# Routing one slot behind x and a softmax per group, in a two-layer decoder with routed experts

### Which function is being tuned?

```python
x = x + _L0_xattn_ref(_layernorm(x, axis=-1), ctx_1024, ctx_1024, ...)
x = x + _L0_ffn_ref(_layernorm(x, axis=-1), L0_ffn_gate_w, ...)
...
# in _L0_ffn_ref (E = 16 experts):
logits = flat_x @ gate_w.T
scores = jax.nn.softmax(logits, axis=-1).T
topk_weight, topk_idx = jax.lax.top_k(scores, C)
...
# in _L1_ffn_ref (E = 8 experts):
router_logits = jnp.einsum('gth,he->gte', x.astype(jnp.float32), w_router.astype(jnp.float32))
router_probs = jax.nn.softmax(router_logits, axis=-1)
gate, idx = jax.lax.top_k(router_probs, K)
```

### What does the change do?

The routing steps stand at other slots: statistics at 41 to 43 with two rows of blocks per slot, normalisation on Pool at 44, transposes, eviction and the store of the rows at 46, logits at 50. In the cycle of eight slots the bank's order was T, Q, routing transposes, K, logits, V, projection; it becomes T, Q, logits, K, V, routing transposes, projection, and the waits are set to match. DVE reads the logits out of psum with a maximum and a subtraction (50), ACT takes the exponential (51), DVE sums, inverts and multiplies (52), all on one group's rows. The `softmax` function and its two calls are gone. The statistics tiles lose their second buffer, and the pipeline is two slots shorter.

```diff
-    last = 8 * (ALL - 1) + 54
+    last = 8 * (ALL - 1) + 52
...
-        stats = sb("stats", [P, 2, GB, 6], F32)
+        stats = sb("stats", [P, GB, 6], F32)
...
-        r_stats = sb("r_stats", [P, 2, GB, 6], F32)
+        r_stats = sb("r_stats", [P, GB, 6], F32)
...
+        r_top = sb("r_top", [P, 2, GB], F32)
+        r_top_done, r_exp_done, r_total_done, r_share_done = (sem(f"r_{x}_done") for x in ("top", "exp", "total", "share"))
+        probs_of = lambda t: router.logits[:, GB * t:GB * t + GB, :]
+        to_each = lambda ap: ap.rearrange("p (b e) -> p b e", e=1).to_broadcast([P, GB, router.n_exp])
...
# SyncE: store of the routing rows
-                    if (t := routed_at(s, 50)) is not None:
+                    if (t := routed_at(s, 46)) is not None:
...
# Pool: routing norm
-                    if (t := routed_at(s, 48)) is not None:
+                    if (t := routed_at(s, 44)) is not None:
...
# ACT
-                    if (t := routed_at(s, 50)) is not None:
+                    if (t := routed_at(s, 51)) is not None:
+
+                        act.wait_ge(logits_done, t + 1)
+                        nc.scalar.activation(probs_of(t), probs_of(t), ACT.Exp).then_inc(r_exp_done, 1)
+                    if (t := routed_at(s, 46)) is not None:
...
# DVE
+                    if (t := routed_at(s, 50)) is not None:
+
+                        dve.wait_ge(logits_made, t + 1)
+                        made = ps_a[:, 0:GB * router.n_exp].rearrange("p (b e) -> p b e", b=GB)
+                        nc.vector.tensor_reduce(r_top[:, 0], made, AX.X, ALU.max).then_inc(r_top_done, 1)
+                        dve.wait_ge(r_top_done, t + 1)
+                        nc.vector.tensor_tensor(probs_of(t), made, to_each(r_top[:, 0]), ALU.subtract).then_inc(logits_done, 1)
                     if (t := routed_at(s, 52)) is not None:
 
-                        dve.wait_ge(logits_made, t + 1)
-                        nc.vector.tensor_copy(router.logits[:, GB * t:GB * t + GB, :],
-                                              ps_a[:, 0:GB * router.n_exp].rearrange("p (b e) -> p b e", b=GB)).then_inc(logits_done, 1)
-                    if (t := routed_at(s, 47)) is not None:
+                        dve.wait_ge(r_exp_done, t + 1)
+                        if t >= 1:
+                            dve.wait_ge(r_share_done, 2 * t)
+                        nc.vector.tensor_reduce(r_top[:, 1], probs_of(t), AX.X, ALU.add).then_inc(r_total_done, 1)
+                        dve.wait_ge(r_total_done, t + 1)
+                        nc.vector.reciprocal(r_top[:, 1], r_top[:, 1]).then_inc(r_share_done, 1)
+                        dve.wait_ge(r_share_done, 2 * t + 1)
+                        nc.vector.tensor_tensor(probs_of(t), probs_of(t), to_each(r_top[:, 1]), ALU.mult).then_inc(r_share_done, 1)
+                    for r in range(GB):
+                        if (t := routed_at(s, 42 + r // 2)) is not None:
... (bn_aggr as before)
+                    if (t := routed_at(s, 43)) is not None:
... (variance step as before)
-                        if (t := routed_at(s, 42 + r)) is not None:
+                        if (t := routed_at(s, 41 + r // 2)) is not None:
... (bn_stats as before)
# PE: projection
+                        if (t := q - 1 - (ALL - NG)) >= 0:
+                            pe.wait_ge(r_hT_done, t + 1)
...
# PE: logits, in front of K
                     if (t := routed_at(s, 50)) is not None:
                         q = ALL - NG + t
 
-                        pe.wait_ge(r_h_done, t + 1)
+                        pe.wait_ge(r_hT_done, t + 1)
                         if q + 5 < ALL:
                             pe.wait_ge(q_copied, nth_plain(q + 5))
                         else:
                             pe.wait_ge(x_done, min(q + 2, ALL))
+                        for r in range(GB):
+                            ins = mm(ps_a[:, r * router.n_exp:(r + 1) * router.n_exp], hT_of(t)[:, r * P:(r + 1) * P],
+                                     router.weights[:], start=True, stop=True)
+                        ins.then_inc(logits_made, 1)
+                    if (t := routed_at(s, 46)) is not None:
+                        q = ALL - NG + t
+
+                        pe.wait_ge(r_h_done, t + 1)
+                        pe.wait_ge(v_done, min(q + 5, ALL))
+                        pe.wait_ge(x_done, q + 1)
+                        if t >= 1:
                             pe.wait_ge(logits_done, t)
                         for r in range(GB):
                             ins = nc.tensor.transpose(ps_a[:, r * P:(r + 1) * P], r_h[:, t % 2, r, :], c.ident[:])
                         ins.then_inc(r_hT_made, 1)
...
# PE: K, and V without its wait
                         if (t := q - 5 - (ALL - NG)) >= 0:
-                            pe.wait_ge(r_hT_done, t + 1)
+                            pe.wait_ge(logits_done, t + 1)
...
-                    softmax(nc, c, name, N_EXP0, logits)
...
-                    softmax(nc, c, name, N_EXP1, logits)
```

More of the change, by code:

```diff
@@ L624, in _ @@
                         nc.vector.tensor_tensor(x_of(q), x_of(q), four(ps_a[:]), ALU.add).then_inc(x_done, 1)
-                    if (t := routed_at(s, 52)) is not None:
-                        dve.wait_ge(logits_made, t + 1)
-                        nc.vector.tensor_copy(router.logits[:, GB * t:GB * t + GB, :],
-                                              ps_a[:, 0:GB * router.n_exp].rearrange("p (b e) -> p b e", b=GB)).then_inc(logits_done, 1)
-                    if (t := routed_at(s, 47)) is not None:
+                    if (t := routed_at(s, 50)) is not None:
[4 more added lines that the diff above has]
+                        nc.vector.tensor_tensor(probs_of(t), made, to_each(r_top[:, 0]), ALU.subtract).then_inc(logits_done, 1)
+                    if (t := routed_at(s, 52)) is not None:
+                        dve.wait_ge(r_exp_done, t + 1)
[8 more added lines that the diff above has]
+                        if (t := routed_at(s, 42 + r // 2)) is not None:
+                            dve.wait_ge(r_stats_done, GB * t + r + 1)
+                            if r == 0 and t >= 2:
+                                dve.wait_ge(r_h_done, t - 1)
+                            nc.vector.bn_aggr(r_mean_var[:, t % 2, r, :], r_stats[:, r, :]).then_inc(r_mv_done, 1)
+                    if (t := routed_at(s, 43)) is not None:
                         dve.wait_ge(r_mv_done, GB * (t + 1))
@@ L647, in _ @@
                                 dve.wait_ge(bo_done if of(q).biased else x_done, nth_biased(q) if of(q).biased else q + 1)
-                            nc.vector.bn_stats(r_stats[:, t % 2, r, :], c.x[:, GB * t + r, :]).then_inc(r_stats_done, 1)
+                            nc.vector.bn_stats(r_stats[:, r, :], c.x[:, GB * t + r, :]).then_inc(r_stats_done, 1)
                     if (q := group_at(s, 5)) is not None:
@@ L665, in _ @@
                                     dve.wait_ge(h_done_act, nth_causal(q - 2))
-                            nc.vector.bn_aggr(mean_var[:, q % 2, r, :], stats[:, q % 2, r, :]).then_inc(mv_done, 1)
+                            nc.vector.bn_aggr(mean_var[:, q % 2, r, :], stats[:, r, :]).then_inc(mv_done, 1)
                     for r in range(GB):
@@ L670, in _ @@
                                 x_ready(dve, q)
-                            nc.vector.bn_stats(stats[:, q % 2, r, :], c.x[:, GB * (q % NG) + r, :]).then_inc(stats_done, 1)
+                            nc.vector.bn_stats(stats[:, r, :], c.x[:, GB * (q % NG) + r, :]).then_inc(stats_done, 1)
                     if rel and 50 <= s < 68:
@@ L882, in _ @@
                         ins.then_inc(r_hT_made, 1)
-                    if (t := routed_at(s, 52)) is not None:
-                        q = ALL - NG + t
-                        pe.wait_ge(r_hT_done, t + 1)
[L887 to L892, removed]
                     if (q := group_at(s, K_AT)) is not None:
@@ L914, in _ @@
                         cross, nk = of(q).cross, of(q).nk
-                        if (t := q - 5 - (ALL - NG)) >= 0:
-                            pe.wait_ge(logits_done, t + 1)
                         if of(q).rope:
@@ L1022, in shape_constants @@
             "buckets": np.ascontiguousarray(np.concatenate([hot, hot[:, ::-1]], 1))}
[L1025 to L1051, removed]
 def store_probs(nc, sp, probs, table, n_exp, stored):
```

### Where does the old version spend its time?

One profiled execution on the slowest core, in us unless ns is written; L12 is line 12 of the kernel. 1 busy time (PEld: TensorE's weight loads), 2 busy tenths in 40 slices (PEclk: granted clock), 3 DMA queues, 4 the chain that ended last, 5 costly groups with the idle time before them and its releaser, 6 DMA issues. The chain is left out here.

```text
span 2187.7 us, 71030 instructions
## 1 busy us (share of the span) xinstructions
PE 1691.0 (77%) x29612; PEld 1111.4 (51%) x29614; DVE 1312.9 (60%) x2693; ACT 1163.5 (53%) x1630; POOL 1238.6 (57%) x1113
## 2 busy tenths in 40 slices
PE   4888888998958937877777628889988999998244
PEld 2555555666636824554444404545555566665133
DVE  2677765666527776866665425787774455554463
ACT  2677777777723425644444305656665666665032
POOL 4355444666534608888888745767775354452134
PEclk9899998999968968989888858999997999999557
DMA  5444443545411113333333344333433344443122
GB/s 167 137 139 144 146 140 113 152 146 153 144 55 29 39 49 88 69 70 68 70 69 57 37 99 140 118 102 118 128 112 114 102 139 139 140 138 103 40 73 38
DMA packets 225507, 225.66 MB, mean 103 GB/s; under 512 B 62336, under 2 KB 171696, under 8 KB 225200
## 3 DMA queue, kind: packets, MB, share of 16 engines
q1 hardware_dynamic: 199856, 201.62, 30.5%
q0 software_dynamic: 25344, 19.62, 6.5%
HBM read 143.12 MB, written 78.42 MB: 101 GB/s over the span
## 5 line engine op out<-in xcount | busy, mean ns | idle before, releaser
L474 ACT ACTIVATE A_probs<-A_ps_ring 128x1024 f32<-128x1024 f32 (+1 forms) x512 | 524.5, 1025 | 316.9 <-PE A_ps_ring L809 313.1
L597 DVE TENSOR_REDUCE A_row_max<-A_ps_ring 128x8 bf16<-128x1024 f32 (+1 forms) x512 | 516.0, 1008 | 275.1 <-PE A_ps_ring L725 271.5
L827 PE MATMUL A_ps_o<-A_probs,A_v_ones 128*32 128x128 f32 x8192 | 339.5, 285 | 13.7 <-POOL A_probs L461 11.6
L1477 POOL DMA_INDIRECT M_experts_rows<-table,M_experts_index x144 | 179.4, 1246 | 144.2 <-DMA M_experts_index<-list 101.5
L1491 POOL DMA_INDIRECT acc<-M_experts_res,M_experts_index x128 | 210.0, 1640 | 43.7 <-issue 42.4
L827 PEld LDWEIGHTS A_ps_o<-A_probs,A_v_ones 128*32 128x32 f32 x8192 | 197.4, 111 | 71.0 <-POOL A_probs L461 13.7
L725 PE MATMUL A_ps_ring<-A_k_parts,A_q_parts 32*128 32x128 f16 (+1 forms) x4096 | 189.3, 211 | 30.6 <-ACT A_probs L474 24.4
L740 PE MATMUL A_ps_ring<-A_q_parts,A_k_parts 32*128 32x128 f16 x4096 | 209.8, 221 | 0.0
L809 PE MATMUL A_ps_ring<-A_max_rows,sel 32*128 32x128 bf16 x4096 | 204.4, 218 | 0.0
L725 PEld LDWEIGHTS A_ps_ring<-A_k_parts,A_q_parts 32*128 32x128 f16 x4096 | 111.4, 95 | 156.7 <-issue 132.1
L1561 ACT ACTIVATE M_experts_act_g<-M_experts_ps_g 128x512 f32<-128x512 f32 x128 | 75.8, 594 | 189.8 <-PE M_experts_ps_u L1739 189.8
(11 more groups left out here) (232 smaller groups left out, 3840.3 us busy)
## 6 DMA issues: line engine op xcount, KB each, us to landing
A_q_parts<-parts_q SPq DMA_DIRECT2D x128, 256.0 KB, 3.3
parts_q<-A_q_both SPq DMA_DIRECT2D x64, 256.0 KB, 2.5
A_k_parts<-parts_k SPq DMA_DIRECT2D x64, 256.0 KB, 3.1
numerators<-A_raw SPq DMA_DIRECT2D x64, 256.0 KB
A_outT<-numerators SPq DMA_DIRECT2D x64, 256.0 KB, 3.3
A_outT<-reciprocals SPq DMA_DIRECT2D x64, 256.0 KB, 3.2
A_k_parts<-parts_k SPq DMA_DIRECT2D x64, 154.0 KB, 2.8
parts_k<-A_k_both SPq DMA_DIRECT2D x32, 256.0 KB, 3.0
```

What stands on the lines that cost most here:

```text
L474: nc.scalar.activation(probs[0:nk, n % 4, :], ring[0:nk, (2 * s) % 3].rearrange("p j n -> p (j n)"), ACT.Exp, scale=scale).then_inc(exp_do ...
L597: nc.vector.tensor_reduce(row_max[:, b % 2, 2 * half:2 * half + 2, 0:4], ring[:, (2 * s + 1) % 3, :, 0:4 * nk].rearrange("p j (g k) -> p j ...
L827: ins = mm(ps_o[32 * g:32 * g + VW, j * P:(j + 1) * P], v_ones[:, q % 3, r, 4 * j + g, :], probs[:, n % 4, (4 * jj + g) * P:(4 * jj + g + ...
L1477: nc.gpsimd.indirect_dma_start(out=rows[:, q, t, :], out_offset=None, in_=table, in_offset=bass.IndirectOffsetOnAxis(ap=index[:, e, at:at ...
```

### How long did it take before?

| what | us |
|---|---|
| time, median of 3 runs | 2195.2 (2182.29 to 2198.77) |
| the profiled execution: time / span | 2189.39 / 2187.7 |
| PE, DVE, ACT, POOL busy | 1691.0, 1312.9, 1163.5, 1238.6 |
| 500 to 615 us (routed groups, layer 0): PE busy, granted clock | 103.17 of 115, 0.97 |
| 615 to 655 us (tail, layer 0): PE busy, granted clock | 15.56 of 40, 0.61 |
| 1900 to 2020 us (routed groups, layer 1): PE busy, granted clock | 114.16 of 120, 1.00 |
| last add to x in the second layer's pipeline, L624 | starts at 2034.83 |

### What happened to the run time?

Faster: a run takes 1.1% less time than it did.

| | time, median | ratio to the kernel before | 95% interval |
|---|---|---|---|
| before | 2196.98 us (2182.29 to 2205.22, 4 runs) | | |
| changed | 2170.1 us (2168.92 to 2178.88, 4 runs) | 0.9894 | 0.986 to 0.9928 |

The account below looks back on a forecast made before the run. Time was set by pipelined attention stages with PE nearly always busy, and the serial tail behind each routed stage's last group. Gains of 12 + 7.6 + 2, about 22 us, gave 2173 us, range 2161 to 2186.

Parts of the forecast that it names:

- two serial tails: Behind the last attention group of each routed stage: 12 us less in the first layer, 7.6 us in the second.
- The statistics held by the logits of the group before: Last group's routing norm on DVE: variance step 6 us earlier in the first tail, nearly 5 us in the second.
- The softmax block: From last logits to the next block: one group's softmax and one gap remain, 5.2 us less in first tail, 2.7 second.
- The reciprocals on SyncE: First tail: SyncE no longer holds the last reciprocals behind a routing store, another 1 us less.
- DVE's extra work per group: Inside the pipeline: DVE gets about 0.7 us more per group, off the path.
- Two microseconds inside the pipeline: PE loses its wait for the routing norm, 5.5 us over twelve groups; counted as 2 us gained.
- The way to the other side: New DVE chain and Pool work delay bank handovers over 1 us in 32 groups, PE stalls: 2205 us; no separate chance.

Follow-up runs that it names:

- early norm: Kernel before with statistics at slots 41 to 43, routing norm on Pool at 44, row store at 46, old bank order and softmax block kept: 2173.05 us, ratio 0.9885.

### Why was the prediction right, and where it was not?

**The main cause: two serial tails became shorter.** The tail is the stretch from the start of the last exponential of the attention to the first step of the block behind the softmax. It took 43.8 us in the first layer and 39.3 us in the second; with the change it took 31.9 and 31.0 us, 20.2 us less of a profiled span that fell by 20.5 us. The same kernel profiled again had 30.7 and 30.6 us. The forecast put the gain there, 12 us and 7.6 us, added 2 us inside the pipeline and came to 2173 us, 22 us less; 2170.1 us were measured, by the ratio 23 us less (16 to 31). That the span and the tails agree to 0.3 us is partly luck: up to the first tail the profile with the change was 2.3 us shorter, between the tails 0.3 us and behind the second 1.7 us longer.

**The statistics held by the logits of the group before: right, and well sized.** The forecast said that the last group's statistics stood on DVE behind the logits of the group before, and that its variance step would move up by 6 us in the first tail and by nearly 5 in the second. The kernel before, first tail, from Pool's norm of the group before the last to the last statistics of the last group:

```profile
639.34 1.04 POOL L441 TENSOR_TENSOR A_r_h<-A_r_h,A_r_rstd 128x512 f32<-128x512 f32 x1
...
642.23 1.89 PE L890 MATMUL A_ps_a<-M_front_router,M_hT_all 128*128 128x16 f32 x8 [0.69 <-ACT M_hT_all L516]
644.15 0.22 DVE L629 COPY M_probs<-A_ps_a 128x64 f32<-128x64 f32 x1 [6.16 <-PE A_ps_a L890]
...
644.77 0.26 DVE L648 BATCH_NORM_STATS2 A_r_stats<-x 128x6 f32<-128x128 f32 x1
```

DVE stood idle for 6.16 us for those logits and did the last statistics behind them. With the change the logits of the group before start right after the last add:

```profile
633.59 1.86 PE L902 MATMUL A_ps_a<-M_front_router,M_hT_all 128*128 128x16 f32 x8 [0.87 <-DVE x L632]
...
635.48 0.23 DVE L638 TENSOR_REDUCE A_r_top<-A_ps_a 128x4 f32<-128x64 f32 x1 [0.18 <-PE A_ps_a L902]
...
636.04 0.45 DVE L668 BATCH_NORM_STATS2 A_r_stats<-x 128x6 f32<-128x128 f32 x2
```

Counted from the last add the variance step moved from 10.04 to 3.99 us and from 8.84 to 3.92 us. With only the statistics moved to the earlier slots, the stretches behind the last add fell from 25.8 and 21.9 us to 21.5 and 15.1; with Pool's norm moved too, to 19.1 and 15.1. So in the second layer DVE's order was all of it, and in the first layer, where Pool also adds the bias, Pool's order was a third of it.

**The softmax block: right in kind, a little small in size.** The forecast took 5.2 and 2.7 us off the stretch from the end of the last logits to the block behind the softmax; 5.7 us (8.58 to 2.90) and 3.3 us (5.98 to 2.72) went. One group's softmax was put at 1.8 us and took 1.5: six small steps of DVE and ACT of 0.18 to 0.26 us each. The page "Perfetto Trace Analysis" of the Trainium skill, section "Optimizing Scalar/DVE Operations", puts the fixed part of a DVE operation on psum at about 125 ns, twice that as the profile shows it, and on SBUF at about 60 ns. The trace does not show such a difference between the two: the maximum over 128x64 out of psum took 0.23 us and the sum over 128x64 out of SBUF 0.22 us, and even the reciprocal over 128x4 on SBUF took 0.18 us. With the per-group softmax as the only change the kernel took 2190.2 us against 2195.8, 7 us less by the ratio (2 to 12); the stretches behind the last adds were 7.6 us shorter.

**The reciprocals on SyncE: the hold was there, but removing it did not give the microsecond.** The forecast counted 1 us because the last reciprocals of the attention's sums would no longer stand behind a store of routing rows. SyncE loads the sums, DVE inverts them and SyncE stores them. First layer, the kernel before, then the changed one:

```profile
622.51 0.33 SPq L326 DMA_DIRECT2D A_sums<-sums  x1
...
624.66 0.55 DVE L689 RECIPROCAL A_sums<-A_sums 128x64 f32<-128x64 f32 x1 [1.45 <-DMA A_sums<-sums]
...
626.01 0.37 SPq L366 DMA_DIRECT2D table<-A_r_h  x1
...
626.43 0.50 SPq L334 DMA_DIRECT2D reciprocals<-A_sums  x1
```

```profile
620.18 0.33 SPq L330 DMA_DIRECT2D A_sums<-sums  x1
...
622.32 0.22 DVE L638 TENSOR_REDUCE A_r_top<-A_ps_a 128x4 f32<-128x64 f32 x1
...
623.24 0.53 DVE L709 RECIPROCAL A_sums<-A_sums 128x64 f32<-128x64 f32 x1
...
623.80 0.32 SPq L338 DMA_DIRECT2D reciprocals<-A_sums  x1
```

The hold did vanish: in the first layer the store had gone out 1.2 us after DVE had made the reciprocals, and with the change it goes out at once. But DVE reaches them later, because the statistics and the logits of an earlier group, which wait for an add to x, stand in front of them: 3.1 us after the load of the sums was issued and not 2.2 in the first layer, 2.5 and not 1.6 in the second, where there had been no hold to remove. From load to store it was 3.9 us and became 3.6 (3.4 when profiled again) in the first layer, and 2.2 and became 3.1 (3.2) in the second, so over both layers about half a microsecond was lost. This is the step that failed: what stood ahead of the reciprocals on SyncE was looked at, and what would stand ahead of them on DVE was not. The whole stretch from the last exponential to the last add does not settle it: it was 18.1 and 17.4 us, with the change 17.9 and 17.2, and profiled again 16.6 and 16.8, of which 0.8 us in the first layer is that the stored reciprocals were read back 1.45 us and not 2.26 us after their store was issued. The hold can also cost more than was assumed: in the first layer load and store lay 6.6 us apart with only the statistics moved and 6.8 us with only the per-group softmax.

**DVE's extra work per group: twice the forecast.** It was put at 0.7 us per group, off the critical path. From 400 to 600 us in the first layer the five DVE steps of the new softmax take 1.74 us per group by their means, where the copy that they replace took 0.22. Most of the difference is one step, the product with the reciprocals: it takes 0.91 us by its mean and 0.22 us for the last group, when Pool is idle. The changed kernel:

```profile
529.39 1.04 POOL L441 TENSOR_TENSOR A_r_h<-x,A_r_mean_var 128x512 f32<-128x512 f32 x1
...
529.65 0.86 DVE L650 TENSOR_TENSOR M_probs<-M_probs,A_r_top 128x64 f32<-128x64 f32 x1
```

Pool's step ends at 530.43 and the product at 530.51. In each of the first twelve routed groups of that layer the product takes 0.86 or 1.12 us and ends 0.08 or 0.09 us behind this step of Pool.

**Two microseconds inside the pipeline: not resolved.** PE's wait for the routing norm was 5.5 us over twelve groups on the weight load and did vanish. In its place PE's wait for the row maxima of DVE rose from 5.0 to 12.8 us over 200 us of the first layer. It was 11.1 us with the new slots and the new order of the psum bank but without the per-group softmax. With the early norm under the old order of the bank it was 4.3 us, and 3.9 us with the per-group softmax added: so it comes with the new order of the bank and not with the softmax. With the new order and no softmax it is another small DVE step, the variance step of the attention's own norm, that stands beside Pool and takes 0.91 us by its mean, against 0.15 us in the kernel before. That these held steps are what PE then waits for is likely and not shown. The median time from one add to the next over the routed groups of the first layer, without the last two, was 17.2 us before; all five profiles with the old bank order, that one among them, have 17.02 to 17.59 us, the three with the new one 16.84 to 16.96. So the new order seems to save something per group there, from under 0.1 us to 0.8, by a median in one profile each. In the second layer it costs: 20.75 us in all five with the old order, 20.79 or 20.80 in the three with the new. No run resolves the 2 us of the forecast in the whole time.

**The new bank order is not what brought the gain.** The early norm with the old order took 2173.1 us, and with the softmax per group 2167.5 us, against 2195.8 us for the kernel before on the same chip; the new slots with the new order and no softmax took 2176.1 us. After the last add the kernel with the early norm, the per-group softmax and the old order needs 13.4 and 11.9 us to the next block, and the full change 14.0 and 13.8, because under the new order DVE still waits for the logits of the group before, between two halves of the last statistics. A few microseconds were left lying there. Whether the whole time differs is open: 2167.5 and 2170.1 us were not measured side by side.

**The way to the other side did not come true.** It had each of 32 groups a microsecond slower through stalls at the bank handovers; the cost per group in the second layer is 0.04 us.

**What stays open.** By the ratios the whole times and the tails do not agree. On one chip the new slots and bank order without the softmax gained 19 us where the tails gained 12.0, the per-group softmax alone 7 us against 4.0, the early norm with the old bank order 25 against 15.1, and both together 29 against 24.1. On a second chip the statistics alone gained 6 us against 8.2 and the full change 13 us (7 to 19) against 21.9. Much of this goes with the granted clock of TensorE over a whole run. The kernel before had a median of 0.891 in its 17 runs on the first chip, which took 2195.8 us, and of 0.897 in its 19 runs on the second, which took 2185.5 us; within each chip its slower runs are mostly those with the lower clock. If only the runs with a clock of at least 0.896 are taken on both sides, the kernel before has 2190.2 us (6 runs) and 2185.5 us (12 runs), and the gains by the medians become 14.1, 6.6, 18.1 and 22.7 us on the first chip and 5.5 and 18.6 us on the second, each within 3.3 us of what the tails say. That cut was chosen with the times at hand, and it leaves three to seven runs of each changed kernel, so it supports the tails as the cause and is no measurement of its own. Why the kernel before ran at a lower clock on one chip is open.

### What carries over to other kernels?

At the end of a software pipeline an in-order engine meets the steps of its last groups without the main work between them. Write the order of each engine's last twenty instructions down, and look for a step of the last group that stands behind a wait of the group before; here the variance step moved four slots earlier, which cost nothing that could be seen in the middle (20.75 us per group of the second layer both ways) and gave 5 to 7 us at the end. Do it for every engine on the chain, the one that issues DMAs too: here a hold of 1.2 us was removed from SyncE in one layer, and one of 0.9 us appeared on DVE in both. And a block over all rows behind the pipeline costs its own time and a barrier, while at the end the same work per group is paid once, for the last group (8.6 us became 2.9 in the first layer). When small steps are added to DVE inside the pipeline, look at what Pool does beside them: in the first layer the product here took four times as long beside Pool as alone.

### What did the runs show of the hardware?

The granted clock of TensorE fell to half at different moments in two profiles of the same program. In one it was 0.57 from 1996 to 2000 us and 0.50 to 2006 us while PE was busy for 9.9 of 10 us, and in the other 1.00 from 1996 to 2000 us. The last scores of the attention and a group's transposes ran in the low stretch (the four transposes took 1.12 us, where 0.66 us is seen at full clock), and the second last add to x came 19.6 us after the one ahead of it and not 16.3. The page "TensorE: Matmul & The Clock Gate" of the Trainium skill, section "What's actually happening", says that at a kernel's start the number of slow matmuls varies from run to run of one kernel. These two profiles show a difference of that kind some 2000 us behind the start. In the tails the clock is low in all profiles: the last logits take 1.87 to 1.89 us there, while the logits of an earlier group took 1.07 us in the kernel before at 615.50, with the clock at 1.00 from 615 to 620 us.

Over whole runs of the kernel before, a lower granted clock goes with a longer time. On one chip its six runs with a mean clock of 0.896 to 0.899 took 2188.6 to 2194.4 us and its nine with 0.885 to 0.891 took 2191.6 to 2209.8; on the other the three at 0.903 took 2174.7 to 2181.6 us and the five at 0.891 to 0.894 took 2191.6 to 2198.8.

A small step of DVE can take four times its time beside a step of Pool. In the changed kernel the softmax's product over 128x64 took 0.86 us where it ran beside Pool's subtraction of the mean, a step over 128x512 with two inputs, and ended 0.08 or 0.09 us after it in each of ten groups; for the last group, with Pool idle, it took 0.22 us.
